# Two-layer feature crossing over 32 embedding tables: a block becomes all 64 dimensions of 8 samples

## The edit

A block is now all 64 dimensions of 8 samples, and the 32 tables come as one array (laid out by the host before the launch). A row's place is its id plus the first row of its table, added by one VectorE operation. Two indirect transfers give a block: 128 partitions (table and sample quarter) times two rows of 64. These are stored to HBM straight from `emb`, so the packing, the turn by TensorE and the copy out of PSUM are gone. The sums of a sample lie within a block: ScalarE writes the rectified outputs to SBUF (two operations in a step) and VectorE reduces them for two blocks at once. The loads of the top net's weights are issued later, and the split of one of them is moved behind the last step.

```diff
-            def gather(f, par, ids_of_f):
-                nc.gpsimd.indirect_dma_start(emb[:, f, par, :], None, tables[f],
-                                             bass.IndirectOffsetOnAxis(ap=ids_of_f, axis=0))\
-                    .then_inc(gathered, 16)
+            def gather(slot, rows):
+                for u in range(2):
+                    nc.gpsimd.indirect_dma_start(emb[:, slot, u * D:u * D + D], None, table,
+                                                 bass.IndirectOffsetOnAxis(ap=rows[:, u:u + 1], axis=0))\
+                        .then_inc(gathered[slot], 16)
...
-                        if todo and (n == 2 if c % 2 else n in (0, 2, 3)):
-                            f = todo.pop(0)
-                            gather(f, to, ids_now[:, to, f:f + 1])
-            pool.wait_ge(ids_loaded, 16)
-            for f in range(F):
-                gather(f, 0, ids_sb[:, f:f + 1])
+                        if n == 2 and more:
+                            gather((c + AHEAD) % 4, rows)
+            pool.wait_ge(rows_ready, 1)
+            for t in range(2):
+                gather(t, rows_sb[:, 2 * t:2 * t + 2])
             nc.gpsimd.memset(far_stack[:, :].bitcast(fp32), 1.0).then_inc(ones_set, 1)
-            pool.wait_ge(gathered, GATHERED)
-            pick_ids(1, 1)
-            pool.wait_ge(ids_picked, 1)
-            for c in range(AHEAD, BPG):
-                for f in gathers_of(c):
-                    gather(f, 1, ids_now[:, 1, f:f + 1])
+            for t in range(2, 4):
+                gather(t, rows_sb[:, 2 * t:2 * t + 2])
+            for t in range(4, AHEAD):
+                pool.wait_ge(x_stored, 32 * (t - 3))
+                gather(t - 4, rows_sb[:, 2 * t:2 * t + 2])
...
-                nc.scalar.activation(stage[:, par, :, :], src, ACT.Copy).then_inc(staged, 1)
...
-                nc.scalar.activation(turned_x[:, par, :], turn_x, ACT.Copy).then_inc(x_copied, 1)
...
-                    nc.scalar.dma_start(dst, turned_x[:, slot % 2, :]).then_inc(x_stored, 16)
+                    nc.scalar.dma_start(dst, emb[:, slot, :]).then_inc(x_stored, 16)
...
+            def relu0_direct(t, slot):
+                wait(act, out0_ready, t + 1)
+                wait(act, summed0, t - 3)
+                nc.scalar.activation(direct0[HID:P, slot, :], out0[HID:P, :], ACT.Relu).then_inc(direct0_ready, 1)
+
+            def relu1(t, slot):
+                wait(act, split_used, NSP * (t + 1))
+                wait(act, summed1, t - 3)
+                nc.scalar.activation(direct1[:, slot, :], out1[slot % 2][:, :], ACT.Relu, bias=b1_sb[:, 0:1])\
+                    .then_inc(direct1_ready, 1)
...
                 round_pair(t, 2)
                 round_pair(t, 3)
+                if not (known(t) and t == 0):
+                    relu1(t - 1, (s - 1) % 4)
                 round_pair(t, 4)
...
                 round_pair(t, 6)
+                if not (known(t) and t == T - 1):
+                    relu0_direct(t + 1, (s + 1) % 4)
...
-                nc.vector.scalar_tensor_tensor(acc0[HID:P, :], out0[HID:P, :], 0.0, acc0[HID:P, :],
-                                               op0=ALU.max, op1=ALU.add).then_inc(pooled0, 1)
...
-                nc.vector.scalar_tensor_tensor(acc1[:, :], out1[par][:, :], b1_minus[:, 0:1], acc1[:, :],
-                                               op0=ALU.max, op1=ALU.add).then_inc(pooled1, 1)
...
+            def sum1(t, slot):
+                wait(dve, direct1_ready, t + 2)
+                nc.vector.tensor_reduce(top_b[:, bass.ds(t * SB, 2 * SB)],
+                                        over_dimensions(direct1, slice(0, P), slot), axis=AX.X, op=ALU.add)\
+                    .then_inc(summed1, 2)
...
-                nc.tensor.matmul(turn_x, stage[:, par, :, :].rearrange("p f d -> p (f d)"), ident_sb[:, :],
-                                 start=True, stop=True, is_transpose=True).then_inc(x_turned, 1)
```

More of the change, by code:

```diff
@@ L4, with cin_tower_program @@
 from contextlib import ExitStack
-def cin_tower_program(nc, ids, ident, w0_fwd, w0_rev, w0_far, w1, w1_plain, b1, dense, wt1a, wt1b, bt1, wt2, bt2,
-                      wt3, tables, y):
+def cin_tower_program(nc, ids, firsts, w0_fwd, w0_rev, w0_far, w1, w1_plain, b1, dense, wt1a, wt1b, bt1, wt2, bt2,
+                      wt3, table, y):
     fp32 = mybir.dt.float32
@@ L16, in cin_tower_program @@
     Q = 32
-    F = len(tables)
-    D = tables[0].shape[1]
+    F = Q
+    D = table.shape[1]
     B = y.shape[0]
[L20 to L24, removed]
+    SB = 8
+    N = SB * D
+    T = B // SB
+    GROUP = 16
+    G = T // GROUP
+    AHEAD = 6
     NR = F // 4
@@ L32, in cin_tower_program @@
     J2 = wt2.shape[2] // P
-    GATHERED = 16 * F
     STACK = 3 * Q + 2
@@ L60, in sem @@
             return ctx.enter_context(nc.semaphore(name))
-        ids_sb = sb("ids_sb", [P, G * F], mybir.dt.int32)
-        ids_now = sb("ids_now", [P, 2, F], mybir.dt.int32)
-        ident_sb = sb("ident_sb", [P, P])
+        ids_sb = sb("ids_sb", [P, 2 * T], mybir.dt.int32)
+        firsts_sb = sb("firsts_sb", [P, 2 * T], mybir.dt.int32)
+        rows_sb = sb("rows_sb", [P, 2 * T], mybir.dt.int32)
+        rows_now = sb("rows_now", [P, 2, 2 * GROUP], mybir.dt.int32)
         w0_sb = sb("w0_sb", [P, Z0, P])
@@ L71, in cin_tower_program @@
         b1_sb = sb("b1_sb", [P, 1])
-        b1_minus = sb("b1_minus", [P, 1])
-        b1_sum = sb("b1_sum", [P, 1])
         bt1_sb = sb("bt1_sb", [P, J1])
@@ L76, in cin_tower_program @@
         wt3_sb = sb("wt3_sb", [P, J2])
-        emb = sb("emb", [P, F, 2, D])
-        stage = sb("stage", [P, 2, F, ND])
-        turned_x = sb("turned_x", [P, 2, P])
+        emb = sb("emb", [P, 4, 2 * D])
         feat = sb("feat", [P, 2, RT, N])
@@ L88, in cin_tower_program @@
         low = sb("low", [P, NSP, 2, N], fp32r)
-        acc0 = sb("acc0", [P, N])
-        acc1 = sb("acc1", [P, N])
+        direct0 = sb("direct0", [P, 4, N])
+        direct1 = sb("direct1", [P, 4, N])
         top_a = sb("top_a", [P, B])
@@ L114, in cin_tower_program @@
         full_ps = ps("full_ps", [P, 2, N])
-        turn_x = base[:, 0:P]
         banks = [out0[:, :], hid[0][:, :], hid[1][:, :], base[:, :], full_ps[:, 0, :], full_ps[:, 1, :],
@@ L121, in cin_tower_program @@
         ids_loaded = sem("ids_loaded")
-        ids_picked = sem("ids_picked")
-        gathered = sem("gathered")
-        ident_loaded = sem("ident_loaded")
+        rows_ready = sem("rows_ready")
+        rows_picked = sem("rows_picked")
+        gathered = [sem(f"gathered_{i}") for i in range(4)]
         w0_loaded = sem("w0_loaded")
@@ L133, in cin_tower_program @@
         b1_loaded = sem("b1_loaded")
-        b1_scaled = sem("b1_scaled")
         ones_set = sem("ones_set")
@@ L137, in cin_tower_program @@
         wt2_loaded = sem("wt2_loaded")
-        staged = sem("staged")
-        x_turned = sem("x_turned")
-        x_copied = sem("x_copied")
         x_stored = sem("x_stored")
@@ L150, in cin_tower_program @@
         out0_ready = sem("out0_ready")
-        pooled0 = sem("pooled0")
+        direct0_ready = sem("direct0_ready")
         hid0_ready = sem("hid0_ready")
@@ L161, in cin_tower_program @@
         split_used = sem("split_used")
-        pooled1 = sem("pooled1")
-        folded0 = sem("folded0")
-        folded1 = sem("folded1")
+        direct1_ready = sem("direct1_ready")
+        summed0 = sem("summed0")
+        summed1 = sem("summed1")
         top_sum = sem("top_sum")
@@ L210, in _ @@
             sp.dma_start(ids_sb[:, :], ids).then_inc(ids_loaded, 16)
-            sp.dma_start(ident_sb[:, :], ident).then_inc(ident_loaded, 16)
+            sp.dma_start(firsts_sb[:, :], firsts).then_inc(ids_loaded, 16)
             sp.dma_start(w0_sb[:, :, :], w0_fwd).then_inc(w0_loaded, 16)
@@ L217, in _ @@
             sp.dma_start(w1_plain_sb[:, :, :], w1_plain).then_inc(w1_plain_loaded, 16)
[L218 to L224, removed]
             def load_features(slot, part):
@@ L256, in _ @@
                 load_features(1, part)
+            sp.dma_start(bt1_sb[:, :], bt1).then_inc(top_loaded, 16)
+            sp.dma_start(bt2_sb[:, :], bt2).then_inc(top_loaded, 16)
+            sp.dma_start(wt3_sb[:, :], wt3).then_inc(top_loaded, 16)
+            sp.dma_start(wt2_sb[:, :], wt2.rearrange("p i j -> p (i j)")).then_inc(wt2_loaded, 16)
+            sp.dma_start(top_a[0:HID, :], dense).then_inc(top_loaded, 16)
+            sp.dma_start(wt1a_sb[:, :], wt1a).then_inc(top_loaded, 16)
+            sp.dma_start(wt1b_sb[:, :], wt1b).then_inc(top_loaded, 16)
             sp.wait_ge(base_ready, 1)
@@ L311, in far_low, with pick_rows @@
                                         far_stack[0:Q, :].bitcast(fp32), op=ALU.subtract).then_inc(far_split, 2)
[L313 to L323, removed]
-            def group(g, par):
[L326 to L332, removed]
+            def pick_rows(g, par):
```

(181 more changed lines are left out.)

## What the kernel has to compute

```python
def cin_layer(h, x0, W, b):
    z = einsum('bhd,bmd->bhmd', h, x0).reshape(bsz, H * M, d)
    return relu(einsum('bcd,oc->bod', z, W) + b[None, :, None])

e = stack([tbl_f[ids[:, f]] for f in range(32)], axis=1)   # 1024 x 32 x 64
out0 = cin_layer(e, e, W0, b0)                             # W0: 128 x 1024
direct1 = cin_layer(out0[:, :64], e, W1, b1)               # W1: 128 x 2048
z = sum(concatenate([out0[:, 64:], direct1], axis=1), axis=-1)
h = concatenate([z, dense_ctx], axis=1)
y = relu(relu(h @ W_top1 + b_top1) @ W_top2 + b_top2) @ W_top3
```

## Where the time went without the edit

| what | us |
|---|---|
| time, median of 3 runs | 2070.61 (2069.79 to 2071.22) |
| the profiled execution: time, and its span | 2070.1, 2068.2 |
| busy in the span: PE, DVE, ACT, POOL | 2002.7, 1955.1, 1587.7, 1930.0 |
| first layer-1 matmul starts | 68.12 |
| first matmul behind the last step starts | 2037.65 |
| in 1000 to 1400 us: busy PE, DVE, ACT, POOL | 399.24, 392.58, 318.15, 389.86 |
| in 1900 to 2000 us: busy PE, DVE, ACT, POOL | 100.00, 99.33, 80.53, 86.39 |

### One profiled run, no edit

The page is one execution under the profiler, slowest core; times in us unless marked ns, Lnnn a source line. Parts: engine busy times, 40 slices in busy tenths (PEclk is TensorE's granted clock), DMA queues, the critical chain, the costliest instruction groups (busy, mean ns, idle before and its releaser), DMA issues.

```text
span 2068.2 us, 32843 instructions
## 1 busy us (share of the span) xinstructions
PE 2002.7 (97%) x7256; PEld 1348.2 (65%) x7256; DVE 1955.1 (95%) x1827; ACT 1587.7 (77%) x2274; POOL 1930.0 (93%) x1036
## 2 busy tenths in 40 slices
PE   0799999999999999999999999999999999999999
PEld 0466666666666666666666666666666666666666
DVE  0899999999999999999999999999999999999994
ACT  1687787787787787787788787787777887778874
POOL 7899999999999999999999999999999999888883
PEclk9999999999999999999999999999999999999999
DMA  3867667676667676676766765676766666766650
GB/s 101 205 173 182 157 173 177 162 180 167 155 178 175 171 178 160 163 183 162 178 165 166 180 176 152 171 181 162 182 168 152 186 170 167 173 157 175 170 138 0
DMA packets 237658, 339.78 MB, mean 164 GB/s; under 512 B 47855, under 2 KB 81007, under 8 KB 237458
## 3 DMA queue, kind: packets, MB, share of 16 engines
q1 hardware_dynamic: 192530, 313.96, 59.6%
q10 hardware_dynamic: 36864, 16.79, 3.3%
q0 software_dynamic: 8192, 8.40, 2.2%
HBM read 322.18 MB, written 16.78 MB: 164 GB/s over the span
## 4 chain that ended last, share of the span: by engine, by line
PE 81%; POOL 9%; issue 5%; DVE 2%; ACT 1%; DMA 0%; ACTq 0%; SPq 0%; DVEq 0%; POOLq 0%
PE out L682 18%; PE out L706 17%; PE out L697 17%; PE out L699 17%; PE out L713 9%; POOL low L294 5%; POOL emb L298 3%; PE out L688 1%; DVE full L544 1%; ACT high L408 1%; DVE prod L529 1%; PE base L673 1%; POOL far L306 1%; DVE low L554 0%; DVE full_ps L547 0%
## 5 line engine op out<-in xcount | busy, mean ns | idle before, releaser
L294 POOL TENSOR_TENSOR low<-full,high 128x1024 fp32r<-128x1024 f32 x640 | 1523.2, 2397 | 45.9 <-ACT high L408 38.8
L408 ACT ACTIVATE high<-full 128x1024 fp32r<-128x1024 f32 x640 | 668.0, 1051 | 165.4 <-DVE full L544 157.2
L544 DVE TENSOR_TENSOR full<-hid,feat 128x1024 f32<-128x1024 f32 x640 | 767.7, 1216 | 14.0 <-issue 8.2
L697 PE MATMUL out<-high,w_high 128*128 128x512 f32 x1792 | 762.1, 425 | 4.2 <-ACT high L408 4.2
L699 PE MATMUL out<-high,w_low 128*128 128x512 f32 x1792 | 707.7, 395 | 0.0
L706 PE MATMUL out<-low,w_high 128*128 128x512 f32 x1792 | 618.6, 426 | 2.6 <-POOL low L294 2.6
L682 PE MATMUL out<-prod,w_sb 128*128 128x512 f32 x1024 | 484.3, 596 | 5.8 <-DVE prod L529 5.8
L706 PEld LDWEIGHTS out<-low,w_high 128*128 128x128 f32 x1792 | 333.9, 189 | 172.4 <-issue 71.9
L697 PEld LDWEIGHTS out<-high,w_high 128*128 128x128 f32 x1792 | 337.3, 188 | 112.5 <-issue 20.5
L699 PEld LDWEIGHTS out<-high,w_low 128*128 128x128 f32 x1792 | 337.0, 188 | 105.0 <-issue 30.6
L554 DVE TENSOR_TENSOR low<-full_ps,high 128x1024 fp32r<-128x1024 f32 x256 | 311.1, 1215 | 9.2 <-ACT high L408 8.9
(11 more groups left out here) (79 smaller groups left out, 815.5 us busy)
## 6 DMA issues: line engine op xcount, KB each, us to landing
feat<-features_by_row SPq DMA_DIRECT2D x2304, 128.0 KB, 3.4
features_by_row<-turned_x ACTq DMA_DIRECT2D x256, 64.0 KB
far_x<-features_by_row SPq DMA_DIRECT2D x128, 64.0 KB
emb<-in_tbl_dram,ids_now POOLq DMA_INDIRECT x224
full<-in_w_dram SPq DMA_DIRECT2D x1, 1024.0 KB, 7.7
emb<-in_tbl_dram,ids_sb POOLq DMA_INDIRECT x32
wt_sb<-in_wt_dram SPq DMA_DIRECT2D x1, 512.0 KB, 8.4
w_sb<-in_w_fwd_dram SPq DMA_DIRECT2D x1, 256.0 KB
```

Of the source, the lines that this page charges most:

```text
L294: nc.gpsimd.tensor_tensor(low[:, j, :, :], full[:, BY_POOL.index(i), :, :], high[:, j, :, :].bitcast(fp32), op=ALU.subtract).then_inc(low_ ...
L408: nc.scalar.activation(high[:, j, :, :], src, ACT.Copy).then_inc(high_ready, 1)
L544: nc.vector.tensor_tensor(full[:, n, :, :], hidden, partners, op=ALU.mult).then_inc(full_ready, 1)
L697: nc.tensor.matmul(out1[par][:, :], w1_high[:, j, half, :], high[:, j, half, :], start=(i == 0 and half == 0), stop=False)
```

## On the chip

Run time went down by 1.4%.

The changed kernel takes 2040.47 us (median of 4 runs, 2040.05 to 2040.90) against 2070.6 before: 0.9855 of the time, 95% interval 0.9838 to 0.9872. Its profiled execution has a span of 2038.8 us, against 2068.2.

What follows compares the result with a forecast made beforehand. It took the wait for 32 gathers to bound the start, and TensorE and GpSimd, both full, the steps, with GpSimd holding them. 2070.6 - 38 - 3 + 3 + 6 gave about 2038, stated as 2036 us, 2016 to 2053 eight times in ten.

Steps and rivals of the forecast that it cites:

- The start: Before layer 1: two gathers suffice for the first store, at about 9 us; layer 1 begins near 30, 38 us earlier.
- GpSimd will hold the step: Steady steps: GpSimd keeps five low parts and two gathers, holding about 15.4 us; the turns bring 3 us in all.
- The additions to the steps: Steps: 3 us saved by the turns, against 3 us for late gathers and 6 us for back-to-back gathers.
- The 0.05 us a step for two gathers back to back: GpSimd's gathers in the steps: two back to back may cost this much more than single ones, 6 us.
- The last steps: The last 20 steps get gathers that they did not have, about 3 us more.
- The way to slower: VectorE's reduce keeps 1052 ns per 512 columns: steps of 15.75 us, about 2079 us; slower was given 0.05.
- ScalarE had room: Steps: ScalarE gets about 0.6 us a step more and has room, at 318 busy of 400.

## Looking back

### Why the prediction was right, and where its sizes were off

**The main cause.** The kernel became 30 us faster (2070.6 to 2040.5 us) because its first step starts 34.4 us earlier (layer 1 begins at 33.72 us for 68.12), while its steps take 4.9 us more. Before, each gather brought 128 samples of one table, so all 32 had to land before any block of features was whole; now two gathers make a block. With 28 idle gathers put ahead of the first ones, so that 32 must land again, the changed kernel took 2072.39 us, 1.0011 of the kernel before. So the wait for gathers takes back 31.1 of the 34.4 us; the other 3.3 us stay in that run, and the longer steps outweigh them.

**The start was forecast as 38 us earlier and measured as 34.4.** This is the term with the largest error: the sum took the first store at about 9 us, GpSimd's far product (its part of layer 0, pairs of tables 16 apart) near 20 and layer 1 near 30. The first store came at 12.12 us. The estimate of the gathers and their landing left out that the layer-1 weights, 1 MB and 128 KB, are in flight at that time: from the issue of the needed gather to the first store it took 6.75 us, and 2.43 us when these loads were moved behind it. The Trainium skill, page "DMA: Bandwidth & Descriptors", section "SWDGE vs HWDGE vs iDMA", says that GpSimd's transfers and those of the other issuers feed different queues inside the same DMA engines, which take turns between them; the two runs agree with a gather that shares engines with the load. Moving the loads gave only 0.83 us at the first layer-1 matmul, though, with the weights now late and the far product hardly earlier (21.84 us for 21.98), so the first store alone does not explain the missing 3.6 us.

The larger part lies further on. GpSimd was done with its twelve gathers at 20.15 us, as forecast, but the far product came at 21.98, 1.84 us later, as its operand was still being loaded. From there to layer 1 it took 11.74 us and not the 9.35 of before. The timelines show where, first before the change:

```profile
56.30 5.20 PE L682 MATMUL out<-prod,w_sb 128*128 128x512 f32 x8 [5.76 <-DVE prod L529]
63.44 0.50 PE L688 MATMUL out<-far_stack,w_stack 98*128 98x512 f32 x1 [1.94 <-POOL far_stack L310]
```

and after it:

```profile
22.45 6.24 PE L620 MATMUL out<-prod,w_sb 128*128 128x512 f32 x8 [22.45 <-DVE prod L504]
28.12 0.80 PE L626 MATMUL out<-far_stack,w_stack 98*128 98x512 f32 x1
...
30.13 0.59 ACT L412 ACTIVATE direct<-out 64x512 f32<-64x512 f32 x1
```

Before, TensorE had finished the eight layer-0 matmuls that stand ahead of the far matmul and waited 1.94 us for GpSimd's operand. Now that operand is made at 26.58 us, and the far matmul follows at 28.12, 1.5 us later, right behind the layer-0 matmuls: VectorE's second product, which four of them need, waits 2.12 us for feature loads. From the far matmul to layer 1 it is 5.60 us and not 4.68. Some 0.6 us of that is the change's own: ScalarE now rectifies the direct outputs of layer 0 (0.59 us, at 30.13) ahead of the first high part. A path measured while something else was late is shorter than the same path when it leads.

**"GpSimd will hold the step" was right.** The forecast said that taking the turn from TensorE and 0.4 us from VectorE would bring little, as GpSimd keeps five low parts and two gathers in a step. The measured steps are 15.43 us for 15.39, and in 1000 us of the changed kernel GpSimd waits for no other engine. TensorE's own pace did fall, from 15.31 to 15.15 us, and every other step shows it; the steps between grew from 15.53 to 15.76, with TensorE waiting there for GpSimd's low parts, so that the pair is as long as GpSimd's work. Without gathers in the steps all took 15.15 us and the kernel 2001.77 us. Busy shares alone hid this: TensorE was 97% busy in both kernels.

**The additions to the steps were forecast as 6 us net and measured as 4.9.** The 0.05 us a step for two gathers back to back was a guess too low: the idle time at the gathers grew by 8.5 us in 1000, about 0.13 us a step, and with the gathers put apart the kernel took 2032.45 us, 8 us less. Several things held the total down. GpSimd's own operations became a little shorter (low part 2394 ns for 2398, gather 958 for 970, the far ones 1272 and 1274 for 1299 and 1289), which is about 0.07 us a step. And before, GpSimd waited at most 6.7 us in 1000 for TensorE and ScalarE, up to 0.10 us a step, which is gone; that is also all that a faster TensorE could give. The last steps make a part of the 4.9: the kernel before issued its last gather at 1715.53 us, and its last 19 steps, measured from one far matmul to the next, took 290.51 us, nearly all of them TensorE's 15.31; in the changed kernel, with gathers in most of them, they took 292.31. So 1.8 us stand there, where the forecast had 3 less some 0.5 for the turns.

**The way to slower did not come.** It was that the reduce keeps its rate of 1052 ns for 512 columns and VectorE sets steps of 15.75 us. The new reduce takes 1208 ns for 1024 columns, and VectorE went from 392.58 to 386.78 us busy in 400. The old one summed 4 numbers 128 columns apart for each output, the new one 64 neighbours; which of the two, the distance or the number of outputs, costs the time was not run. The Trainium skill, page "VectorE: DVE Perf Modes", section "The perf-mode tier table (the rule you actually need)", has the reduce only in its slowest mode, the one that fp32 products run in; the trace agrees for the new form, whose 1208 ns are those of a product of the same size (1217), and not for the old, which took 1.7 times as long for a column.

**ScalarE had room.** It was forecast to get about 0.6 us a step more and got 0.69: two rectifications (670 and 594 ns) for a packing and a copy (299 and 271). It was 335.94 us busy in 400 against 318.15, and with the gathers gone it held no step.

### What to carry to other kernels

When an engine is near full in every stage, look at the start first: ask how much data must have arrived before the first unit of work is whole, and choose the tiling so that it is little. Before deciding which engine to relieve, look for the one that waits for no other: here that was GpSimd, 94% busy, with nothing but issue between its operations, and not TensorE, 97% busy. Work taken from TensorE shortened every other step by 0.16 us and came back as a wait in the next (15.15 and 15.76 us in turn), so judge a saving by the whole period and not by the steps in which it shows. On an engine that is full, the order of its instructions counts too: with the two gathers of a step put apart, the kernel took 8 us less.

### What the runs showed of the hardware

- An indirect gather of 128 rows costs GpSimd 0.96 us, and 0.31 us of issue ahead of it behind another gather, but 0.16 us behind an elementwise operation.
- Such a gather took 2.4 to 2.5 us from issue to the start of what waits for it without the loads of the layer-1 weights beside it, and 6.75 us with them (1 MB and 128 KB).
- VectorE's reduce took 1052 ns for 512 columns in sums of 4 numbers 128 columns apart, and 1208 ns for 1024 columns in sums of 64 neighbours.
